# Mixture-of-experts loop: the w1/w3 product in three fp32r products of split operands instead of one fp32 product

**Profile.** The page is one execution under the profiler, slowest core; times in us unless marked ns, Lnnn a source line. Parts: engine busy times, 40 slices in busy tenths (PEclk is TensorE's granted clock), DMA queues, the critical chain, the costliest instruction groups (busy, mean ns, idle before and its releaser), DMA issues.

```text
span 653.9 us, 9184 instructions
## 1 busy us (share of the span) xinstructions
PE 529.8 (81%) x3050; PEld 425.0 (65%) x3054; DVE 363.1 (56%) x790; ACT 330.8 (51%) x830; POOL 220.7 (34%) x234
## 2 busy tenths in 40 slices
PE   3944956166545979999999999999999999999936
PEld 2723844023223879999999988786776776677734
DVE  5949997999998165445465432375333333321116
ACT  1637654345536656677676634633444454454410
POOL 2021001022423520122210124127677677777520
PEclk9985888577875889999999999999999999999979
DMA  8970000008200000000000001111677677887557
GB/s 276 383 261 1 1 0 0 0 2 267 67 1 1 1 25 25 26 25 26 1 26 1 1 0 37 35 27 34 193 205 219 204 211 205 233 230 219 169 221 266
DMA packets 44050, 67.40 MB, mean 103 GB/s; under 512 B 11149, under 2 KB 27142, under 8 KB 43876
## 3 DMA queue, kind: packets, MB, share of 16 engines
q1 hardware_dynamic: 36836, 64.62, 31.6%
q0 software_dynamic: 7168, 2.20, 1.7%
HBM read 66.81 MB, written 17.72 MB: 129 GB/s over the span
## 4 chain that ended last, share of the span: by engine, by line
PE 53%; DVE 28%; ACT 5%; issue 5%; DMA 4%; POOL 3%; SPq 1%; POOLq 0%; DVEq 0%
PE ps L1066 10%; PE ps L1083 7%; PE ps L930 5%; PE ps L888 5%; PE ps L719 4%; PE ps L720 3%; PE ps L721 3%; DVE region L1714 3%; PE ps L1056 2%; DMA region<-y_rows 2%; PE ps L919 2%; PE ps L902 2%; PE ps L1074 2%; PE ps L795 2%; DVE region L1658 2%
## 5 line engine op out<-in xcount | busy, mean ns | idle before, releaser
L1066 PE MATMUL ps<-region 128*128 128x352 f32 x256 | 86.4, 460 | 0.3 <-issue 0.3
L1858 DVE SCALAR_TENSOR_TENSOR region<-region,ps 128x176 f32<-128x176 f32 x64 | 25.4, 397 | 102.6 <-ACT region L1383 102.6
L719 PE MATMUL ps<-nTh,high 128*128 128x272 f32 (+2 forms) x248 | 75.3, 304 | 8.8 <-ACT region L1294 8.8
L1714 DVE TENSOR_TENSOR region<-ps,region 32x136 f32<-32x136 f32 x128 | 38.1, 297 | 73.8 <-PE ps L888 72.3
L679 POOL DMA_INDIRECT y_rows<-region x64 | 65.0, 1015 | 30.4 <-ACT region L1373 13.4
L670 POOL DMA_INDIRECT region<-x_rows,region x64 | 65.7, 1027 | 20.3 <-issue 16.8
L720 PE MATMUL ps<-nTl,high 128*128 128x272 f32 (+2 forms) x248 | 72.6, 293 | 0.0
L629 POOL COPY region<-region 32x544 f32<-32x544 f32 x32 | 26.1, 814 | 133.9 <-DVE region L1733 132.4
L1083 PE MATMUL ps<-region 88*128 88x256 f32 x256 | 65.7, 379 | 0.0
L721 PE MATMUL ps<-nTh,pairs_low 128*128 128x272 f32 x192 | 56.2, 293 | 0.0
L719 PEld LDWEIGHTS ps<-nTh,high 128*128 128x128 f32 (+2 forms) x248 | 47.0, 190 | 11.1 <-ACT region L1294 10.3
(11 more groups left out here) (242 smaller groups left out, 1176.3 us busy)
## 6 DMA issues: line engine op xcount, KB each, us to landing
region<-moe_w SPq DMA_DIRECT2D x64, 352.0 KB, 3.9
region<-moe_w SPq DMA_DIRECT2D x64, 176.0 KB
y_rows<-zrow SPq DMA_DIRECT2D x1, 6528.0 KB, 26.6
region<-y_rows SPq DMA_DIRECT2D x8, 768.0 KB, 9.3
region<-wqkv SPq DMA_DIRECT2D x8, 384.0 KB, 3.0
region<-ffn_w SPq DMA_DIRECT2D x2, 1024.0 KB, 8.2
region<-patches SPq DMA_DIRECT2D x3, 384.0 KB, 8.3
region<-patches SPq DMA_DIRECT2D x1, 1152.0 KB, 10.7
```

The costliest lines, as they stand in the source:

```text
L719: nc.tensor.matmul(out, parts_a[0], parts_b[0], start=first, stop=False)
L1066: mm = nc.tensor.matmul(ps[:, 2 + m % 2, 0:2 * EI], xbT[m % 2][:, c, :], w13[m][:, c, :], start=(c == 0), stop=(c == DC - 1))
L1714: last = V.tensor_tensor(sc[r, s0:s0 + 8, 0:T].rearrange("p (a b) t -> p a b t", a=4), ps[r, 4:8, 0:4 * GW].rearrange("p a (b h t) -> p a ...
```

**Starting point.**

| what | before |
|---|---|
| median of 3 runs | 657.45 us (655.93 to 658.77) |
| the profiled execution's own time | 655.93 us |
| its span | 653.9 us |
| TensorE matmuls busy | 529.8 us (81%) |
| VectorE / ScalarE / GpSimd busy | 363.1 / 330.8 / 220.7 us |
| 480 to 599 us, within the loop: TensorE / VectorE / ScalarE / GpSimd busy | 119.0 / 38.2 / 57.5 / 88.9 of 119 us |
| the same stretch: granted TensorE clock, DMA share | 1.00, 0.76 |
| GpSimd's scatters, 460 to 600 us, waiting for ScalarE L1373 / TensorE L1056 | 7.0 us (9 times) / 5.1 us (11 times) |
| the last gather / the last scatter start | 608.9 / 625.4 us |

**Reference program.**

```python
scores = softmax(xf @ gate_w.T);  _, idx = top_k(scores + gate_b, 6)
xb = zeros((64, 128, 256)).at[expert, place].set(xf[token])      # 128 places for each expert
h  = silu(einsum('ecd,eid->eci', xb, w1)) * einsum('ecd,eid->eci', xb, w3)   # i = 176
yb = einsum('eci,edi->ecd', h, w2)
y  = sum over a token's six experts of yb * weight
z  = silu(xf @ ws1.T) * (xf @ ws3.T) @ ws2.T
return y + z
```

**Change tried.** The transposed rows of an expert and its w1/w3 weights are each split in two fp32r tensors: ScalarE writes the high part (a rounding copy), VectorE the low part (a subtraction, for the weights in place). The product of expert n is then three fp32r products for each contraction half in place of one fp32 product. ScalarE rounds the weights of expert n+2 at the end of step n; VectorE subtracts those of expert n+1 in step n, ahead of its gating. The high and low parts lie in space that earlier stages used.

```diff
+        w13_low = at_word(R1 + w13_at, 4 * DC * 2 * EI, "w13_low")
+        w13_l = [cuts(w13_low, k * DC * 2 * EI, [DC, 2 * EI]) for k in range(4)]
+        xbT_h, xbT_l = ([cuts(pairs_low, (2 * u + k) * DC * CAP, [DC, CAP]) for k in range(2)] for u in range(2))
...
+        w13_h = [cuts(high, k * DC * 2 * EI, [DC, 2 * EI]) for k in range(2)]
...
                     pe.wait_ge(s_got[k], 4 * (e - k) + 16)
-                    need(pe, s_xbT, e - 1)
+                    need(pe, s_xbl, e - 1)
...
                 if 0 <= n < E:
-                    pe.wait_ge(s_xbT, n + 1)
-                    pe.wait_ge(s_w13[m], 4 * (n - m) + 16)
+                    pe.wait_ge(s_xbl, n + 1)
+                    pe.wait_ge(s_w1l, n + 1)
                     need(pe, s_eh, n - 1)
                     for c in range(DC):
-                        mm = nc.tensor.matmul(ps[:, 2 + m % 2, 0:2 * EI], xbT[m % 2][:, c, :], w13[m][:, c, :],
-                                              start=(c == 0), stop=(c == DC - 1))
+                        mm = product(ps[:, 2 + m % 2, 0:2 * EI], (xbT_h[m % 2][:, c, :], xbT_l[m % 2][:, c, :]),
+                                     (w13_h[m % 2][:, c, :], w13_l[m][:, c, :]), c == 0, c == 1)
                     mm.then_inc(s_eh13, 1)
...
-                    nc.scalar.activation(xbT[k % 2], ps[:, k % 2, 0:2 * P].rearrange("p (c n) -> p c n", c=DC),
+                    nc.scalar.activation(xbT_h[k % 2], ps[:, k % 2, 0:2 * P].rearrange("p (c n) -> p c n", c=DC),
                                          ACT.Copy).then_inc(s_xbT, 1)
...
+                if 0 <= n + 2 < E:
+                    e, k = n + 2, (m + 2) % 4
+                    act.wait_ge(s_w13[k], 4 * (e - k) + 16)
+                    need(act, s_eh13, e - 1)
+                    nc.scalar.activation(w13_h[k % 2], w13[k], ACT.Copy).then_inc(s_w1h, 1)
...
+                if 0 <= n + 1 < E:
+                    e, k = n + 1, (m + 1) % 4
+                    dve.wait_ge(s_w1h, e + 1)
+                    V.tensor_tensor(w13_l[k], w13[k], w13_h[k % 2].bitcast(F32), ALU.subtract).then_inc(s_w1l, 1)
+                    dve.wait_ge(s_xbT, e + 1)
+                    need(dve, s_eh13, e - 1)
+                    V.tensor_tensor(xbT_l[k % 2], ps[:, k % 2, 0:2 * P].rearrange("p (c n) -> p c n", c=DC),
+                                    xbT_h[k % 2].bitcast(F32), ALU.subtract).then_inc(s_xbl, 1)
```

More of the change, by code:

```diff
@@ L268, in build @@
         eh = [reg2.cut([P, EI]) for _ in range(2)]
-        xbT = [reg2.cut([P, DC, CAP]) for _ in range(2)]
         ehT = [reg2.cut([EH, 2, CAP]) for _ in range(2)]
@@ L409, in build @@
         s_xbT = sem("s_xbT")
+        s_xbl = sem("s_xbl")
+        s_w1h = sem("s_w1h")
+        s_w1l = sem("s_w1l")
         s_eh13 = sem("s_eh13")
```

**Outcome.** The kernel now needs 0.8% more time.

| | before | after |
|---|---|---|
| median, 8 runs each | 656.70 us (653.51 to 658.77) | 661.94 us (659.35 to 663.53) |
| ratio, 95% interval | | 1.008 (1.0055 to 1.0105) |
| span of the profiled execution | 653.9 us | 660.1 us |
| first expert product starts | 452.4 us | 453.6 us |
| last scatter starts | 625.4 us | 631.4 us |

The account below looks back on a forecast made before the run. TensorE set the pace by a hair; GpSimd would become the bound and take most of the 17 us saved. Some 5 us of waits and 3 at the end, against about 2 at the start, gave 652.0 us, range 645.5 to 660.

Parts of the forecast that it names:

- TensorE's saving: Expert loop, w1/w3 product: six fp32r passes, about 0.93 us, replace four of 0.30 us, freeing 0.26 us per expert, 17 over 64.
- GpSimd as the new bound: Expert loop: GpSimd's gather and scatter, 2.65 us per expert, become the bound, and most of TensorE's 17 us ends there.
- What is left for the kernel: Expert loop: some 5 us of GpSimd's waits and 3 us at the end, less about 2 us at the start.
- waits for late experts: Expert loop: GpSimd's waits for ScalarE and TensorE, only 12 us over the loop, of which some 5 us can be had.
- a gather and a scatter stay 1.33 us apart whatever VectorE does: Expert loop, GpSimd: a gather and a scatter start 1.33 us apart, 2.65 us per expert, with nothing to wait for.
- The way to a slower time named in advance: Expert loop: large subtraction at 1.1 us or lower TensorE clock makes a step 2.8 us, kernel about 665 us; slower 0.18.
- Queues full to the brim: Expert loop: ScalarE at 2.2 and VectorE at 2.3 us per expert stay under 2.65, with little slack after MAX8.
- a price for VectorE of 0.8 to 1.1 us each: Expert loop, VectorE: the added subtraction of 704 weight columns takes 0.8 to 1.1 us per expert.

**Why the prediction was wrong.**

The forecast was 652.0 us, in a range of 645.5 to 660, and a gain; the kernel took 661.94 us, a loss of 5.2 us, outside the range.

The main cause: the subtraction of the weights' low part reads two fp32 inputs from SBUF, and a gather or scatter that GpSimd starts meanwhile does not get on until it is over. That made the 128 gathers and scatters 13.4 us longer in sum (144.1 us in place of 130.7), on the engine that bounds the changed loop. With a VectorE instruction of the same length (0.90 us) and place, but one SBUF input, a MAX8, the kernel took 649.1 us in place of 661.9, and gathers and scatters were back at 1027 and 1015 ns.

**TensorE's saving: right for a pass, somewhat too large in sum.** The prediction took 0.15 to 0.16 us for a pass of 352 columns, 0.93 us for six, and a gain of 0.26 us per expert, 17 us over 64. In the trace the passes start 0.16 us apart, which makes 0.96 us for six against 1.19 us before. A plain step in which TensorE waits for nothing went from 2.49 to between 2.26 and 2.30 us (seen with half of the scatters left out), so the gain is 0.19 to 0.23 us per expert, 12 to 15 us.

**GpSimd as the new bound, which eats most of the saving: right.** With half of the scatters left out the changed kernel fell to 647.6 us while the kernel before stayed at 656.7. The change is worth 9 us there, even with the holds. With the MAX8 in place of the subtraction and all scatters kept, GpSimd got 76 gathers and scatters through in 100 us, 2.63 us for a pair, close to the 2.65 us of the prediction.

**What is left for the kernel, some 6 us: right within a few us.** The prediction counted about 5 us of waits for late experts and 3 at the end, less 2 at the start. It gave no reason for taking 5 us out of 12 us of such waits. GpSimd's idle time before scatters fell from 30.4 to 23.4 us in the changed kernel and to 22.6 with the one-input instruction, 7 to 8 us. The latter kernel was 8.7 us faster than the kernel before (649.1 against 657.8). So without the hold the forecast would have been about 3 us too slow.

**The step that failed: a gather and a scatter stay 1.33 us apart whatever VectorE does.** The sum held GpSimd's 2.65 us per expert (a gather and a scatter) constant and put the two new subtractions on VectorE alone. It asked only whether VectorE and ScalarE stay below 2.65 us, and put the cost of the subtractions to GpSimd at nothing without a reason. The books of GpSimd show what was missing: 13.4 us of holds, less 7.0 of idle time that went away, is 6.4; with a first gather 0.4 us earlier (443.6 against 444.0) the last scatter comes 6.0 us later, and that is what the traces show, 631.4 against 625.4.

**The way to a slower time named in advance was another one.** It had VectorE too slow at 1.1 us for the large subtraction, or a lower clock of TensorE. The subtraction took 0.90 us, and the clock stayed 1.00 from 460 to 615 us. The one dip (0.72 in 454 to 460 us, after a stretch in which TensorE was busy 3.0 of 6 us) came at the loop's start. The trace of the kernel with the MAX8 has no such dip, so a part of its 12.8 us may be the clock's: at 0.72 in place of 1.00, 6 us hold 1.7 us less of TensorE's work, by estimate. That would be the most, and the run with half of the scatters left out had the dip too and took 647.6 us. Queues full to the brim were not the trouble: the kernel with the MAX8 had VectorE busy for 78 of 100 us and was the faster one.

The trace of the kernel before did have a clue. Two subtractions of 704 columns in an earlier stage, of the same kind, took 2.15 us together, and the prediction made of them a price for VectorE of 0.8 to 1.1 us each. One by one, then the two GpSimd copies that started beside them, and all 32 such copies of the kernel (durations in ns, least/median/most):

```profile
L1746 DVE TENSOR_TENSOR shared_low<-region,high x2: 889/1116/1342, 378.7 to 379.5; 128x704 fp32r<-128x704 f32 x2
```

```profile
L629 POOL COPY region<-region x2: 1179/1249/1319, 378.8 to 380.2; 32x544 f32<-32x544 f32 x2
...
L629 POOL COPY region<-region x32: 635/663/1398, 241.5 to 382.1; 32x544 f32<-32x544 f32 x32
```

One subtraction took 0.89 us, which is the price in the loop too, and the other 1.34; the two copies took 1.32 and 1.18 us, where the median of all 32 is 0.66. The spread was a sign that the two engines stop each other, and not a range for the price.

The Trainium skill, on the page "SBUF — State Buffer" in its section "SBUF: two separate sides", says that VectorE and GpSimd share a port pair under an exclusive lock, which a VectorE instruction with two SBUF inputs takes against a GpSimd instruction that reads SBUF, and that the loser blocks fully. The runs agree: two SBUF inputs hold (1.66 and 1.53 us in place of 1.02), one SBUF input does not (0.98 to 1.04), nor does one of PSUM and one of SBUF (1.02). Where the page lets whichever of the two starts first hold the other for the whole instruction, they differ for gathers and scatters: one that had started first by 0.04 us or more left the subtraction at 0.87 to 0.89 us, and one that started within about 0.01 us of it made it 0.92 us at most. In the other pairs GpSimd did hold VectorE, as the page has it: the 1.34 us beside the copies, and 1.47 us for one subtraction that met a GpSimd multiplication.

**What to carry to other kernels.**

Before adding a VectorE instruction beside a busy GpSimd, look at where its inputs lie, and not only at how long it takes: two fp32 inputs in SBUF can lengthen GpSimd's indirect DMA issues, one SBUF input or one in PSUM did not here. When a change shortens the engine that sets the pace by a hair, look for the runner-up and treat everything that touches it as on the path; the same kind of 0.9 us subtraction cost about 1.7 us, not clear of noise, where GpSimd had slack, and 12.8 us where it had none. A group that the change did not touch and whose mean duration moved (1015 to 1116 ns) is the first thing to look for in the trace after.

**What the runs showed of the hardware.**

- An indirect DMA issue of GpSimd (a gather or a scatter) that starts 0.08 to 0.7 us into the subtraction ends 0.89 us after it, however much of the subtraction was left (0.86 to 0.92 us after it in the traces); alone it takes 1.02 us. One that starts within 0.01 us of the subtraction's start or ahead of it runs on beside it and takes 1.02 to 1.04 us. So it is held at its beginning alone.
- With gathers and scatters the hold goes nearly one way only. Six subtractions, in the changed kernel and in the kernel before with the idle subtraction, began within 0.012 us of one and took 0.91 to 0.92 us; all others took 0.87 to 0.89, whichever of the two had started first. A MAX8 in the same position stayed at 0.89. Only the first of the changed kernel's 64 took 1.47 us, and it met one of GpSimd's own multiplications (two of them ran from 450.90 to 452.38 us; the subtraction began at 451.67).
- The hold does not need the rest of the change. Over the loop of the kernel before with an idle subtraction of 704 columns per step (two fp32 inputs in SBUF), 11.1 us of holds came up, against none with a MAX8 of the same length.
